# Moving value stores to another DMA queue and part of a weight reduction to a later stage

### Which function is being tuned?

```python
xn = layernorm(x)                                   # x: (2, 4096, 2048)
x + attn(xn) + ffn(xn)

# attn: 16 heads of 128
q, k = feature_map(xn @ Wq.T) * 128**-0.5, feature_map(xn @ Wk.T)   # layernorm(. * gamma + beta), per head
v = xn @ Wv.T
a = where(causal, (q @ k.T) ** 2, 0)
o = (a @ v) / (a.sum(-1) + 1e-5)                    # then @ Wo.T

# ffn: two linear layers with ternary weights
weight_quant(w) = clip(round(w / mean(|w|)), -1, 1) * mean(|w|)
y = quant(rms(xn)) @ weight_quant(gate_w).T         # 2048 -> 2 * 5632
h = silu(gate) * up
quant(rms(h)) @ weight_quant(down_w).T              # 5632 -> 2048
```

### What was edited?

The value stores are issued on SyncE's DMA queue instead of GpSimd's. The two chunks of |w| after them are dropped, which leaves four per tile in stage 1, and stage 2 takes eight per tile instead of nine. The remaining 72 chunks are taken in stage 3, three after each head, and summed by VectorE. The thresholds that are computed from the sums move behind stage 3, and with them goes one barrier. `lnz`, a scratch tile of stage 3, moves from a chunk buffer to `kg`.

```diff
-    lnz = wfp[0]
+    lnz = kg
...
-    def emit_abs(n):
+    def emit_abs(n, dve=False):
...
+            en, val = abs_sc_ck[slot]
             b.dma("gpsimd", wfp[slot][:], src, s_abs[slot],
-                  waits=[(cS, abs_sc_ck[slot])])
+                  waits=[(CTR[en], val)])
             tgt = wabs_g if which == 0 else wabs_d
...
+            if dve:
+                abs_sc_ck[slot] = ("cV", V(
+                    lambda e, sl=slot, t=tgt, cc=col: e.reduce_sum(
+                        t[:, cc:cc + 1], wfp[sl][:], axis=AX.X,
+                        apply_absolute_value=True), waits=[s_abs[slot]]))
+            else:
+                abs_sc_ck[slot] = ("cS", SC(
+                    lambda e, sl=slot, t=tgt, cc=col: e.activation(
+                        wabs_dump[:], wfp[sl][:], ACT.Abs,
+                        accum_out=t[:, cc:cc + 1]), waits=[s_abs[slot]]))
...
         for h in range(H):
-            b.dma("gpsimd", vsc[h, :, t, :], xnb[slot][:, h * 128:(h + 1) * 128],
+            b.dma("sync", vsc[h, :, t, :], xnb[slot][:, h * 128:(h + 1) * 128],
                   s_kvw[slot], waits=([(cS, sck)] if h == 0 else []))
         st["xnb_free"][slot] = [(s_kvw[slot], s_kvw[slot].n)]
-        emit_abs(2)
...
         pend[0] = (slot, qb_ck, fm_ck)
-        emit_abs(3)
+        emit_abs(2)
...
-    b.wait("sync", s_ktb[0], s_ktb[1])
-    b.wait("gpsimd", s_kvw[0], s_kvw[1])
-    b.barrier(bar)
-
-    assert abs_i[0] == len(abs_chunks), abs_i[0]
...
+    b.wait("sync", s_ktb[0], s_ktb[1], s_kvw[0], s_kvw[1])
     b.barrier(bar)
...
             oz_free[h % 2] = vck
             rz_free = vck
+            emit_abs(3, dve=True)
+
+    assert abs_i[0] == len(abs_chunks), abs_i[0]
...
+    emit_thresh(wabs_g, N_GW, thg_p, thg_m, hmg, 176)
+    emit_thresh(wabs_d, N_DW, thd_p, thd_m, hmd, 88)
```

More of the change, by code:

```diff
@@ L261, in build_nc @@
     abs_i = [0]
-    abs_sc_ck = [0, 0]
-    def emit_abs(n):
+    abs_sc_ck = [("cS", 0), ("cS", 0)]
+    def emit_abs(n, dve=False):
         for _ in range(n):
@@ L720, in build_nc, with emit_thresh @@
             rz_free = vck
+            emit_abs(3, dve=True)
+    assert abs_i[0] == len(abs_chunks), abs_i[0]
+    def emit_thresh(src, n_elems, th_p, th_m, hm, ncols):
+        ngr = ncols // 11
+        V(lambda e, s_=src, ng=ngr: e.reduce_sum(
+            wabs_r.ap()[:, 0:ng].rearrange("p (g o) -> p g o", o=1),
+            s_.ap().rearrange("p (g d) -> p g d", g=ng), axis=AX.X),
+          waits=[(cS, cS.n)])
+        V(lambda e, ng=ngr: e.reduce_sum(wabs_s[:, 0:1], wabs_r[:, 0:ng], axis=AX.X))
+        TE(lambda e: e.matmul(minips[0:1, 0:1], wabs_s[:], onesrf[:],
+                              start=True, stop=True), waits=[(cV, cV.n)])
+        tck = cT.n
+        V(lambda e: e.tensor_copy(mini1[0:1, 0:1], minips[0:1, 0:1]),
+          waits=[(cT, tck)])
+        V(lambda e, n=n_elems: e.tensor_single_scalar(
+            mini1[0:1, 1:2], mini1[0:1, 0:1], 1.0 / n, ALU.mult))
+        V(lambda e: e.tensor_single_scalar(mini1[0:1, 1:2], mini1[0:1, 1:2],
+                                           EPS, ALU.max))
+        vck = V(lambda e: e.tensor_single_scalar(mini1[0:1, 2:3], mini1[0:1, 1:2],
+                                                 0.5, ALU.mult))
+        TE(lambda e: e.matmul(minips[:, 0:2], ones1f[:], mini1[0:1, 1:3],
+                              start=True, stop=True), waits=[(cV, vck)])
+        tck = cT.n
+        V(lambda e, hh=hm: e.tensor_single_scalar(hh[:], minips[:, 0:1], 0.5,
+                                                  ALU.mult), waits=[(cT, tck)])
+        V(lambda e, tp=th_p: e.tensor_copy(tp[:], minips[:, 1:2]))
+        vck = V(lambda e, tm=th_m: e.tensor_single_scalar(
+            tm[:], minips[:, 1:2], -1.0, ALU.mult))
+        return vck
+    emit_thresh(wabs_g, N_GW, thg_p, thg_m, hmg, 176)
+    emit_thresh(wabs_d, N_DW, thd_p, thd_m, hmd, 88)
+    V(lambda e: e.tensor_single_scalar(rsg2[:], rs_g[:], hmg[:, 0:1], ALU.mult))
+    V(lambda e: e.tensor_single_scalar(rsg2u[:], rsg2[:], 2.0, ALU.mult))
     b.barrier(bar)
```

### What does the profiler show before the change?

How to read it: one execution, slowest core, us unless ns; L and a number is a source line. 1 busy time by engine, 2 the same in 40 slices (tenths; PEclk the granted TensorE clock), 3 DMA queues, 4 the chain that set the end, 5 groups by cost and what they waited for, 6 DMA issues and landing times.

```text
span 5302.2 us, 51905 instructions; the slowest of 8 cores (5268.6 to 5302.2 us)
## 1 busy us (share of the span) xinstructions
PE 3034.5 (57%) x13164; PEld 1270.3 (24%) x13416; DVE 1845.9 (35%) x3416; ACT 1814.9 (34%) x2685; POOL 511.9 (10%) x964
## 2 busy tenths in 40 slices
PE   1555555555555555232225656777688999712788
PEld 0222222222222222111111112222233444301333
DVE  0333333333333333144442331222236666433221
ACT  0222222222222222133223445555324444354451
POOL 1111111111111111100000000000000000000000
PEclk9777777777777777666667989999899999855989
DMA  9232222222222222623322112111447667444886
GB/s 174 73 85 81 80 80 80 80 80 81 81 84 84 83 81 75 136 94 103 99 76 74 54 59 79 68 61 58 117 153 234 233 228 235 145 161 152 276 272 190
DMA packets 255372, 628.19 MB, mean 118 GB/s; under 512 B 116336, under 2 KB 128624, under 8 KB 223088
## 3 DMA queue, kind: packets, MB, share of 16 engines
q0 software_dynamic: 80896, 327.22, 20.7%
q1 hardware_dynamic: 174192, 297.64, 17.4%
HBM read 573.34 MB, written 84.93 MB: 124 GB/s over the span
## 4 chain that ended last, share of the span: by engine, by line
PE 36%; DVE 14%; ACT 14%; DMA 14%; issue 10%; POOL 5%; another core or an unknown queue 3%; SPq 2%; DVEq 1%; ACTq 1%; POOLq 0%
PE kv_ps L357 21%; POOL vsc L80 5%; DMA xob<-xown 4%; PE ops L701 3%; ACT s2t L684 3%; SPq L80 2%; PE gps L905 2%; DMA wfp<-gwt_r 2%; DVE s2t L686 2%; PE sps L673 2%; PE zps L705 2%; DMA hgr<-hgscr 2%; ACT sgn L754 2%; ACT sgn L757 2%
## 5 line engine op out<-in xcount | busy, mean ns | idle before, releaser
L357 PE MATMUL kv_ps<-wk_sb,xnT 128*128 128x512 bf16 x2482 | 622.9, 414 | 189.1 <-DMA wv_sb<-wvt 92.4
L357 PE MATMUL kv_ps<-wv_sb,xnT 128*128 128x512 bf16 x2016 | 526.3, 427 | 356.7 <-DVE kg L367 355.0
L332 PE MATMUL tp_ps<-ident,xnb 128*128 128x128 bf16 x640 | 69.1, 271 | 828.3 <-ACT xnT L338 690.7
L276 ACT ACTIVATE sgn<-wfp 128x1024 bf16<-128x1024 f32 x264 | 278.9, 1056 | 655.5 <-DMA wfp<-gwt_r 469.8
L701 PE MATMUL ops<-s2t,vsb 128*128 128x512 bf16 x751 | 295.6, 394 | 276.3 <-DVE s2t L686 226.9
L686 DVE TENSOR_TENSOR s2t<-s2t,msk_sb 128x512 bf16<-128x512 bf16 x512 | 217.5, 425 | 632.9 <-ACT s2t L684 628.2
L684 ACT ACTIVATE s2t<-sps 128x512 bf16<-128x512 f32 x512 | 305.7, 597 | 327.1 <-PE sps L673 282.4
L357 PEld LDWEIGHTS kv_ps<-wk_sb,xnT 128*128 128x128 bf16 x2560 | 266.5, 105 | 536.4 <-issue 290.6
L905 PE MATMUL gps<-terng,xqs 128*128 128x512 bf16 x1379 | 336.9, 397 | 75.2 <-DVE ternu L773 57.3
L357 PEld LDWEIGHTS kv_ps<-wv_sb,xnT 128*128 128x128 bf16 x2048 | 216.9, 107 | 656.1 <-issue 467.8
L1130 PE MATMUL dps<-dtern,hqts 128*128 128x512 bf16 x1379 | 328.2, 398 | 72.0 <-DMA hqts<-hqtd 68.0
(11 more groups left out here) (139 smaller groups left out, 3670.1 us busy)
## 6 DMA issues: line engine op xcount, KB each, us to landing
wfp<-gwt_r POOLq DMA_DIRECT2D x176, 512.0 KB, 4.5
wfpt<-gwt_r POOLq DMA_DIRECT2D x88, 1024.0 KB, 6.6
wfp<-dwt_r POOLq DMA_DIRECT2D x88, 512.0 KB, 4.1
xqs<-xqsc SPq DMA_DIRECT2D x88, 512.0 KB, 4.7
wfpt<-dwt_r POOLq DMA_DIRECT2D x44, 1024.0 KB, 7.4
hqts<-hqtd SPq DMA_DIRECT2D x32, 1408.0 KB, 9.1
xf<-xfull SPq DMA_DIRECT2D x32, 1024.0 KB, 7.6
hgscr<-hgb SPq DMA_DIRECT2D x88, 256.0 KB, 2.8
```

Of the source, the lines that this page charges most:

```text
L276: lambda e, sl=slot, t=tgt, cc=col: e.activation(wabs_dump[:], wfp[sl][:], ACT.Abs, accum_out=t[:, cc:cc + 1]), waits=[s_abs[slot]])
L332: TE(lambda e, bb=bank, f=fc, jj=j, s=src_bf: e.transpose(bb[:, jj * 128:(jj + 1) * 128], s[:, f * 128:(f + 1) * 128], ident[:]), waits=wl ...
L357: TE(lambda e, jj=j, f=fc, w=w_sb: e.matmul(kv_ps[jj][:], xnT[:, f * 128:(f + 1) * 128], w[:, f * DM + jj * 512: f * DM + (jj + 1) * 512], ...
```

### What were the times without the change?

| | before |
|---|---|
| time, median of 2 runs | 5357.08 us (5346.85 to 5367.3) |
| time of the profiled execution | 5303.79 us |
| its span, slowest core | 5302.2 us |
| PE, DVE, ACT, POOL busy | 3034.5, 1845.9, 1814.9, 511.9 us |
| stage 1 (121 to 2180 us) | 2059 us, PE busy 1107.72 us, granted clock 0.75 |
| stage 2 (2180 to 2800 us) | 620 us, PE busy 172.14 us, granted clock 0.61 |
| stage 3 (2800 to 3745 us) | 945 us, PE busy 624.35 us, granted clock 0.94 |
| chain that ended last: PE at L357 | 21% of the span |
| the same: POOL at L80, the value stores `vsc` | 5% |

### What happened to the run time?

Faster: a run takes 8.4% less time than it did.

| | before | after |
|---|---|---|
| time, median | 5353.03 us (10 executions) | 4889.89 us (11 executions) |
| time of the profiled execution | 5303.79 us | 4883.5 us |
| its span, slowest core | 5302.2 us (core 2) | 4882.0 us (core 7) |

The ratio of after to before is 0.9165, with a 95% interval of 0.9127 to 0.9204: faster by 8.35%. In some executions the cores of one die run at a lower granted clock whatever the kernel; these count in the two medians but in none of the ratios and times of experiments here, and without them the changed kernel's executions took 4853.5 to 4893.8 us.

What follows compares the result with a forecast made beforehand. The prediction put ScalarE's wait for weight chunks, behind GpSimd's stores, on the path at each key/value tile boundary. It summed 5357 - 465 - 25 + 128 = 4995 us, took 4990 us, and gave a range of 4915 to 5060 us.

Steps and rivals of the forecast that it cites:

- the path: Key/value stage, tile boundary: ScalarE's 12.90 us wait is on the path; the stores' 8.49 us on SyncE's queue cost nothing.
- the hole: Between one tile's value matmuls and the next's key matmuls: wait and two 1.06 us sums go, 15.0 us per boundary, 465 us.
- the clock: Key/value stage: a shorter hole may leave TensorE less time at the low clock; 25 us credited as an estimate.
- the cost in stage 3: Attention stage: three added sums cost 8 us on each of 16 masked heads, 128 us; the other eight heads hide them.

### Why was the prediction right in direction and too small?

**Main cause.** Before, ScalarE had two sums of |w| in its queue between the evacuation of the values and the copy of the next tile's transposes, and the loads of these sums stood behind sixteen stores (8.49 us) in GpSimd's queue. ScalarE waited 12.90 us for them. The transposes of that tile, core 2 before:

```profile
1254.51 0.61 PE L332 MATMUL tp_ps<-ident,xnb 128*128 128x128 bf16 x8 [0.37 <-PE kv_ps L357]
1270.98 1.01 PE L332 MATMUL tp_ps<-ident,xnb 128*128 128x128 bf16 x8 [15.86 <-ACT xnT L338]
```

The key matmuls started at 1273.33, 18.8 us after the first of them; this stretch is called the hole. After, it is 2.83 us. Stage 1 fell from 2059.2 to 1494.6 us, more than the whole gain of 420.2 us between the profiled executions; stage 3 gave back 152.3 us, of which 7.7 us are thresholds that only moved.

**Which of the two edits did it.** Removing the two sums is enough by itself. With the stores back on GpSimd's queue and all else as changed, the kernel took 4882.3 and 4888.4 us, within the changed kernel's 4853.5 to 4893.8 us, and the key matmuls ran while GpSimd was still issuing the stores. Moving the stores alone gives most of the gain too: 4906.5 us, with stage 1 at 1668.7 us, because the loads of the sums then go out in time, and no cost in stage 3, because no sum moves there. The two edits repair the same wait and do not add up. The Trainium skill, in "DMA: Bandwidth & Descriptors", section "Issuing engines are not separate DMA queues", says that issuing from several engines saves only the time the issuing takes. By the 8.49 us measured for issuing the stores that would be 8.5 us for each boundary between two tiles, an estimate. The runs show more: moving the stores alone shortened stage 1 by 390 us over 31 boundaries, 12.6 us each, as the loads behind them went out earlier and ScalarE's wait of 12.90 us for them shrank to 0.57 and 1.55 us.

**Right: the path.** The prediction named this wait, took it off the path, and charged nothing for the stores on SyncE's queue. The trace agrees: at one boundary of the kernel after, the input load behind them is issued at 955.96 and VectorE starts on an input tile only at 971.39, and with the stores back on GpSimd's queue stage 1 took 1485 to 1491 us on the four cores that kept their clock, about 5 us less than the 1490 to 1496 us of the changed kernel.

**Wrong by a size: the hole.** The prediction took 15.0 us per boundary, the wait and two sums of 1.06 us. Measured, the median hole went from 18.87 us (core 2) to 2.83 us (core 7), 16.04 us: each sum has a read of its accumulator behind it, 0.19 us, and the second eight transposes take 0.61 instead of 1.01 us. Over 31 boundaries that is 32 us more. The same hole came a 32nd time at the end of stage 1, where the last stores held back the barrier: from the last tile's first feature transposes to the next stage 25.1 us before and 16.1 us after, 9 us that weren't counted.

**The step that failed: the clock.** The prediction credited 25 us to a shorter time at the low clock, worked out from no row. A burst is here the matmuls of one tile with one weight, from the first of them to the transposes behind. Measured over 31 tiles, a key burst took 15.39 us before and 13.81 us after (medians of core 2 before and core 7 after), and a value burst 17.03 and 16.71 us: 1.9 us a tile, 59 us. All but one of the 31 key bursts on core 7 of the changed kernel run wholly at the full granted clock, as these two stretches show, the first of before and the second of after.

```profile
1273.30:1288.70 15.40, 15.32 (x63) 6.65 (x64) 0.00 (x0) 0.00 (x0) 0.00 (x0) 0.89 0.07 26
```

```profile
950.70:964.50 13.80, 13.79 (x64) 6.27 (x65) 0.00 (x0) 0.00 (x0) 0.00 (x0) 1.00 0.37 107
```

A granted clock of 1.00 is the level of 2.4 GHz throughout; 0.89 is a burst that begins at 1.2 GHz. The stretch of before already held the price: 15.40 us at 0.89 are 13.7 us at 1.00, and 1.7 us over 31 tiles are 53 us, an estimate for the key bursts alone. That the hole decides it is shown from two sides. With only the stores moved the holes on the eight cores were 5.3 to 9.5 us, and none of the 248 key bursts was shorter than 14.7 us. With an unused ScalarE pass added to the changed kernel the holes were 3.9 to 4.9 us, and 82 of 248 key bursts were long. The Trainium skill, in "TensorE: Matmul & The Clock Gate", section "Loop structure matters more than you think", says that the loop nest decides whether matmuls stay warm, and that a long wait for a DMA between matmuls sends the clock down. The traces agree, with key bursts of 13.8 us behind 2.83 us and 15.4 us behind 18.9 us.

Together the missed sizes are 32 + 9 + (59 - 25) = 75 us, and with the 465 + 25 = 490 us that were predicted they make the 565 us that stage 1 lost.

**Nearly right: the cost in stage 3.** The prediction charged 8 us for each of the 16 heads of the first half of stage 3, whose key blocks VectorE masks, 128 us in all, and nothing for the second half. Measured on the slowest core: 138.8 us, 8.7 us a head. The prediction's sum holds a wait of about 4 us for the third chunk, which was 4.7 us in the mean on that core and 3.3 us on core 0. On the eight cores the first half of stage 3 took 482 to 514 us, against 367 to 375 us before; the medians, 487.9 and 371.2 us, give 7.3 us a head, so that 128 us lies between the two. Leaving out the sums of these heads brought the half back to 371.8 us, while the second half took 597 us with twice the sums, as it had with 24. With two sums a head instead of three the first half took 423.7 us.

**What is left of the miss.** The sum of the prediction was 4995 us, 105 us above the 4889.9 us measured. Its terms add up to 362 us gained, and the profiled executions differ by 420 us: 75 us more than predicted in stage 1, 24 us less from stage 3, and 8 us elsewhere. That is 58 of the 105 us. The other 47 us are no cost in the kernel: the terms were read in a profiled execution of 5303.8 us, among the fastest of before, and taken off a median of 5357 us, while the changed kernel's profile lies only 6.4 us under its median. The range of 4915 to 5060 us had room for either miss, but not for both.

### What carries over to other kernels?

When an engine waits for a load, look at what stands ahead of that load in the issuing queue, and at what stands behind the waiting instruction in the engine's own queue: filler work in front of the critical copy turns its own late load into everybody's wait. Two edits that repair the same wait don't add up, so price the second one after the first: here moving the stores took 390 us off stage 1 by itself, and nothing once the two sums were gone. Filler belongs where its engine isn't needed next and in pieces that are already in the buffers: two chunks in two buffers cost 3.2 us a head, the third 4.0 to 5.5 us more, and all three about 0.6 us where no mask came next. When a gain is forecast, take the time of before and its costs from the same execution.

### What did the runs show that was not expected?

- The chain of waits gave GpSimd's stores 5% of the span, about 265 us, yet putting them back on GpSimd cost nothing. They were on the chain only because a needed load stood behind them.
- The clock does not fall at one sharp length of the hole. On the eight cores of each kernel, holes of 2.8 to 3.5 us were followed by a long key burst in 3 of 248 cases in the changed kernel, holes of 3.9 to 4.9 us in 82 of 248, and holes of 5.3 us and more in all 496. Once it had fallen, it tended to do so again for several tiles: on core 3 of the kernel with the added pass, the last nine tiles, from 1236 us on, all had long bursts.
- A short hole does not guarantee the clock. With the stores back on GpSimd's queue, 32 of 248 key bursts were long behind holes under 3 us, on cores 0 and 1 and on cores 6 and 7 at the same tiles; their granted clock was 0.75 to 0.88, up to 18.1 us for a burst. What caused it is not shown.
- The 16 transposes between the key burst and the value burst do not keep the clock for the latter. In the changed kernel it comes 13.4 us after the key burst, and its 64 matmuls take 16.35 us on core 7 (median), where the same number of key matmuls takes 13.97 us at the full clock.
